# Row gathers through DRAM for the expert tiles, and the results' stores on ScalarE's queue, in a two-layer kernel

## Chip, cores and metric

One core of a Trainium2 chip. The metric is the device time of one execution in microseconds (us), the median of several runs.

## The reference

Two residual layers on x of 4 sequences x 512 tokens x 512 features, all in float32. The first is causal attention (32 query heads and 8 key/value heads of 16, rotary positions) multiplied by a SiLU-gated mixture of experts; the second is a long convolution (an S4 kernel) multiplied by a SiLU-gated linear layer. The change is in the experts of the first layer:

```python
logits = x @ W_gate + b_gate
_, top_idx = jax.lax.top_k(logits, TOP_K)          # TOP_K = 2 of 8 experts
y_all = relu(einsum('bsd,edh->bseh', x, W_e) + b_e)
y = take_along_axis(y_all, top_idx[..., None], axis=2).mean(axis=2)
...
x = x + attention(layernorm(x)) * silu(y)
```

## The kernel before

It runs in three stages. Stage a normalises x, writes the normalised rows to DRAM (`xn_rows`, 2048 rows of 512 floats = 2 KB), projects q, k, v and the gate, and stores the turned high and low parts of q and k to DRAM (`turned_parts`). The routing then sorts the 4096 (token, expert) choices into 39 tiles of 128 rows, one expert to a tile (`MT` = 39; some rows are padding). Stage b runs attention and, between its pieces, the expert products. Stage c gathers each token's two result rows, and runs the second layer.

Stage b goes over 32 groups g = 8 b + h: sequence b and key/value head h (four query heads each). The order on each engine is written out by hand:

- TensorE (PE), `pe_b`, `go`: for each group the first scores of the next group (`scores_1`, L1609, for the row maxima), the second scores of this one (`scores_2`, L1635 and L1638), the value products (`values`, L1662), and quarters of expert tiles or of output projections (`quarters`, L1690 and L1701). The value products of a group go over four diagonal positions in the order 0, 2, 3, 1: position 0 after scores 6 and 7, then the turn of the maxima (L1646), `scores_1` n = 0 and 1 of the group after the next, and, after a gap of quarters, positions 2, 3 and 1.
- VectorE (DVE), `dve_b`, `go`: masks the first scores and takes their maxima (L1409), turns them to rows (`maxima_rows`, L1432), normalises, and turns the gathered expert rows (`expert_x`, L1477) at two places of a group: slot 0 ahead of `maxima_rows`, slot 1 at the group's end.
- ScalarE (ACT), `act_b`, `go`: the exponentials (L1532), the Relu of a finished expert tile (`expert_y`, L1542), and one of the two small DMAs of the row maxima (L1326).
- GpSimd (POOL), `pool_b`, `go`: the causal selects of a group's four diagonal blocks (L1343, in the order 0, 2, 3, 1), and the gathers (L1356). A value product of position j waits for the select of its block.
- SyncE (SP), `sp_b`, `go`, issues DMAs in order: the stores of finished expert tiles (L1779, each waiting for its Relu), the row maxima of the next group (L1326, waiting for L1432), and in odd groups g the stacks of groups g+3 and g+4: `load_stacks`, 12 DMAs of q and k parts (L1319, L1320).

An expert tile's 128 rows lie in SBUF as quarters: partition 32 c + r holds, in its n-th block of 128 floats, quarter c of the row of slot 32 n + r, so that one 32 x 32 block transpose (L1477) makes the left operands of the expert product. Before, four gathers make this layout, one to a block n: 128 pieces of 512 bytes each, with indices 4 token + c (`slots_i`, made by 16 small products in `pe_tokens`, L1199, and three operations in `dve_rows`, L1148 to L1152). `gathers()` gives them out to three slots of a group (after the selects 0, 2 and 1), at most three to a slot; those of tile m wait until tile m-2 is turned:

```python
if m > 1:
    e.wait_ge(m_xt, m - 1)
...
for n in of_quarters:
    e.indirect_dma_start(xg[m % 2][:, n * P:(n + 1) * P], None, xn_q, ...)
```

A group has two or three such gathers to a slot where tiles are due; a pattern of eight groups repeats, as the output projections take four of the 14 units of work.

Of the kernel before, what the change touches and what calls it, by code (L numbers as in the profile page):

```python
# [101 lines left out]
def gathers():  # L102

    waiting, at = [], {}
    for g in range(NB * KV):
        for slot in range(3):
            if slot == 0:
                ready = TURNS.get((*divmod(g - 1, KV), 1), ())
            else:
                ready = TURNS.get((*divmod(g, KV), 0), ()) if slot == 2 else ()  # L110
            waiting += [(m + 2, n) for m in ready if m + 2 < MT for n in range(KB)]
            at[(*divmod(g, KV), slot)], waiting = waiting[:3], waiting[3:]
    assert not waiting
    return at


GATHERS = gathers()


COLS = {}  # L120
_at = 0
for _name, _n in (("ident", P), ("half", 1), ("eps", 1), ("minus", 1), ("mask", S), ("tri", P), ("cos", TPB * 8), ("sin", TPB * 8), ("s4", 16),
                  ("lower", E * E), ("i128", NT), ("i128m", MT + 1), ("tile", MT), ("iota", P), ("tilenum", TOPK * NT), ("part", 1), ("sel", E), ("quarter", 1)):
    COLS[_name] = (_at, _at + _n)
    _at += _n
# [4 lines left out]
def constants():  # L130

    c = np.zeros((P, NCONST), np.float32)

    def put(name, a):
        c[:, COLS[name][0]:COLS[name][1]] = np.asarray(a, np.float32).reshape(-1, COLS[name][1] - COLS[name][0])

    p = np.arange(P)
    put("ident", np.eye(P))
    put("mask", np.where(np.arange(S)[None, :] - (S - P) > p[:, None], NEG, 0.0))
    put("tri", p[:, None] < p[None, :])  # L140
    freq = (np.float32(1.0) / np.float32(10000.0) ** (np.arange(0, HD, 2, dtype=np.float32) / np.float32(HD))).astype(np.float32)
# [12 lines left out]
    put("part", p)  # L154
    put("half", -0.5)
    put("eps", EPS)
    put("minus", -1.0)
    put("quarter", p // 32)
# [59 lines left out]
def build(nc, x_d, wq_d, wk_d, wv_d, wo_d, wg_d, bg_d, we_d, be_d, lam_d, p_d, q_d, vct_d, ct_d, bp_d, dd_d,  # L218
          step_d, wft_d, sc_d, bf_d, const_d, dft_d, out_d):
    ctx = ExitStack()  # L220
    with ctx:
# [14 lines left out]
        y_d = nc.dram_tensor("expert_rows", [MT * P, D], F32).ap()  # L236
        kpad_d = nc.dram_tensor("s4_taps_rows", [P, P + D], F32).ap()
# [4 lines left out]
        xn_q = xn_d.rearrange("n (i f) -> (n i) f", f=P)  # L242
# [29 lines left out]
        slots_i = sb("slots_i", [P, KB, MT], U32)  # L272
# [134 lines left out]
        of_slot, turned_tokens = bank[4][:, 0:2 * MT], bank[4][:, P:P + KB * MT]  # L407
# [56 lines left out]
        def dve_a(e, st):  # L464
# [151 lines left out]
            dve_rows(e, st)  # L616
# [365 lines left out]
        def pe_a(e):  # L982
# [75 lines left out]
            pe_tokens(e)  # L1058
# [84 lines left out]
        def dve_rows(e, st):  # L1143
# [49 lines left out]
        def pe_tokens(e):  # L1193

            t = nc.tensor
            e.wait_ge(r_tokens, 1)
            for n in range(KB):
                for k in range(KB):
                    i = t.matmul(turned_tokens[32 * k:32 * (k + 1), n * MT:(n + 1) * MT], ident[:, 32 * n:32 * (n + 1)],  # L1199
                                 eid_f, start=True, stop=True, skip_group_check=True)  # L1200
            i.then_inc(r_turned, 1)

# [11 lines left out]
        OT_END = used[0]  # L1214
        xg = [take([P, D])]
# [34 lines left out]
        m_xt, m_y, m_ye, r_turned = sem("m_xt"), sem("m_y"), sem("m_ye"), sem("r_turned")  # L1250
        m_x, m_st = sems("m_x", 2), sems("m_st", 2)
# [76 lines left out]
        def pool_b(e, st):  # L1328
# [29 lines left out]

            def go(b):
                for h in range(NG):  # L1360
# [8 lines left out]
                    next_gather(b, h, 1)  # L1369
# [4 lines left out]
                    if (b, h) == (0, 0):  # L1374
                        gather(0)
                        gather(1)
                    next_gather(b, h, 2)

            def next_gather(b, h, slot):

                for m, n in GATHERS[b, h, slot]:
                    gather(m, (n,))
# [51 lines left out]
        def dve_b(e, st):  # L1434
# [37 lines left out]
            def expert_x(m):  # L1472

                e.wait_ge(m_x[m % 2], 16 * KB * (m // 2 + 1))
# [60 lines left out]
        def act_b(e):  # L1535
            a = nc.scalar

            def expert_y(m):
# [3 lines left out]
                a.activation(yo[:, m % 2, :], bank[7], ACT.Relu).then_inc(m_ye, 1)  # L1542

# [230 lines left out]
        def sp_b(e):  # L1774
            def stores(b, h, *gaps):
                for kind, m in ended(b, h, *gaps):
                    if kind == "x":
                        e.wait_ge(m_ye, m + 1)
                        e.dma_start(y_t[m], yo[:, m % 2, :]).then_inc(m_st[m % 2], 16)  # L1779
# [17 lines left out]
            TABLE = {1: (0,), 2: (1,), 3: (2, 3), 4: (4, 5), 5: (6, 7)}  # L1797

            def transform(b, h):

                for n in TABLE.get(h, ()) if b == NB - 1 else ():
# [4 lines left out]
                    c, k = divmod(n, KB)  # L1806
                    e.dma_start(dft[c][:, k, :], dft_d[c, k * P:(k + 1) * P]).then_inc(c_dft, 16)
# [435 lines left out]
```

## Time and profile before

| what | us |
|---|---|
| runs | 667.33, 670.75, 672.5; median 670.75 |
| the profiled execution | 668.65 |
| its span, first to last instruction | 666.8 |
| stage b, about | 129 to 565 |
| PE / DVE / ACT / POOL busy | 621.4 / 552.2 / 287.4 / 348.9 |
| expert tiles, quarter gathers, results' stores | 39, 156, 39 |

In the rows, an instruction is named by its line, engine, operation and tiles, out<-in; the tiles `xg`, `xgt`, `yo`, `pt` and others are parts of `arena`. PE is the matmul, PEld the weight load. A wait is put down to what ended it. "SPq" and "ACTq" are DMA issues of these engines; the time of such a row is the issue, not the transfer. "DMA a<-b" in the chain is the time from an issue until the landing that released the next step.

### The profile page before, as it was taken

The page shows a single profiled execution, that of the slowest core. Times are in us where ns is not written, and L with a number is a line of the kernel's source. Part 1 is how long each engine was busy: PE and PEld are TensorE (multiplying, and loading weights), DVE is VectorE, ACT ScalarE, POOL GpSimd, SP SyncE. Part 2 cuts the span into 40 slices and gives each one's busy share as a digit, 9 for nine tenths or more (in the row PEclk, how much of TensorE's full clock was granted, in tenths as well). Part 3 has the DMA queues.
Part 4 walks back from the last instruction along what each step waited for, and adds up shares of the span by engine and source line. Part 5 has one row for each costly group of instructions (what it writes and reads, how often), then busy time and mean ns, then how long its engine had stood idle before and what let it go on. Part 6 is the DMA issues. An engine that isn't in the chain of part 4 may idle for free.

```text
span 666.8 us, 12332 instructions
## 1 busy us (share of the span) xinstructions
PE 621.4 (93%) x3548; PEld 340.4 (51%) x3574; DVE 552.2 (83%) x1790; ACT 287.4 (43%) x535; POOL 348.9 (52%) x481
## 2 busy tenths in 40 slices
PE   8999999798989999989999999999999999799997
PEld 5888784343433434434443343433444343388886
DVE  6698999669978888979888798897889875789994
ACT  4353225234434444534444444443445344344441
POOL 3777542537666734467473256755326615476620
PEclk9999999569999999999999999999999999899999
DMA  8699989447568454272753617647155428669842
GB/s 268 148 335 268 338 225 179 70 72 185 103 179 156 105 105 73 46 134 85 119 103 67 92 38 122 123 98 128 37 101 97 149 70 242 137 149 216 220 99 79
DMA packets 55567, 92.67 MB, mean 139 GB/s; under 512 B 10328, under 2 KB 23320, under 8 KB 55504
## 3 DMA queue, kind: packets, MB, share of 16 engines
q1 hardware_dynamic: 41890, 66.45, 42.7%
q0 software_dynamic: 8576, 18.62, 13.1%
q10 hardware_dynamic: 5038, 6.84, 4.3%
q8 instruction: 29, 0.48, 0.3%
q14 instruction: 34, 0.28, 0.2%
HBM read 61.93 MB, written 29.43 MB: 137 GB/s over the span
## 4 chain that ended last, share of the span: by engine, by line
PE 52%; DVE 20%; DMA 12%; SPq 6%; issue 6%; POOL 3%; ACT 1%; ACTq 0%; POOLq 0%; DVEq 0%
PE bank L1690 11%; DVE bank L1409 10%; PE bank L1024 8%; DMA qt<-turned_parts 6%; PE bank L1609 6%; PE bank L2163 6%; PE bank L1662 5%; PE bank L1701 4%; PE bank L2168 4%; DMA w_e<-expert_rows,slots 2%; SPq L1320 2%; PE bank L1635 2%; SPq L1319 2%; DMA arena<-xn_rows,slots_i 2%; DVE arena L1409 2%
## 5 line engine op out<-in xcount | busy, mean ns | idle before, releaser
L1409 DVE CUSTOM_DVE_ANT_0 bank<-bank,cst 128x384 f32<-128x384 f32 (+3 forms) x512 | 234.5, 520 | 47.6 <-PE bank L1609 45.2
L1532 ACT ACTIVATE arena<-bank 128x512 f32<-128x512 f32 x320 | 171.5, 599 | 183.5 <-PE bank L1635 141.8
L1356 POOL DMA_INDIRECT arena<-xn_rows,slots_i x156 | 149.7, 959 | 55.3 <-issue 33.5
L1343 POOL TENSOR_SCALAR_AFFINE_SELECT arena<-arena 128x512 f32<-128x512 f32 x128 | 81.4, 656 | 162.7 <-ACT arena L1532 162.4
L1690 PE MATMUL bank<-w_e,arena 128*128 x312 | 161.0, 622 | 4.3 <-issue 4.0
L1609 PE MATMUL bank<-kt,qt 48*128 48x512 f32 (+1 forms) x496 | 113.8, 346 | 8.5 <-DVE arena L1409 4.9
L1609 PEld LDWEIGHTS bank<-kt,qt 48*128 48x128 f32 x496 | 72.3, 192 | 89.5 <-DVE arena L1409 54.6
L1662 PE MATMUL bank<-arena 128*32 128x512 f32 (+3 forms) x1024 | 86.9, 453 | 4.6 <-ACT arena L1532 3.5
L1635 PE MATMUL bank<-qt,kt 50*128 50x512 f32 x256 | 90.1, 459 | 0.2 <-ACT arena L1532 0.2
L1690 PEld LDWEIGHTS bank<-w_e,arena 128*128 128x128 f32 x312 | 53.9, 192 | 57.1 <-issue 54.3
L1409 DVE DVE_READ_ACCUMULATOR2_ANT arena<- 128x1 f32 x512 | 71.0, 139 | 0.0
L1701 PE MATMUL bank<-w_proj,arena 128*128 128x512 f32 x128 | 66.5, 627 | 1.3 <-DVE arena L1459 1.3
L856 POOL TENSOR_TENSOR s_tok<-arena 128x256 f32<-128x256 f32 (+1 forms) x64 | 33.5, 555 | 26.6 <-DVE arena L543 21.2
L1024 PE MATMUL bank<-proj_high,xh 128*128 128x264 f32 (+1 forms) x128 | 46.0, 359 | 0.6 <-DVE xl L524 0.6
L1662 PEld LDWEIGHTS bank<-arena 128*32 128x32 f32 x1024 | 24.7, 110 | 42.5 <-issue 21.9
L1635 PEld LDWEIGHTS bank<-qt,kt 50*128 50x128 f32 x256 | 42.8, 189 | 4.3 <-ACT arena L1532 3.1
L1542 ACT ACTIVATE arena<-bank 128x512 f32<-128x512 f32 x39 | 23.4, 600 | 49.4 <-PE bank L1690 49.4
L1024 PE MATMUL bank<-proj_low,xh 128*128 128x264 f32 (+1 forms) x128 | 43.5, 340 | 0.0
L1024 PE MATMUL bank<-proj_high,xl 128*128 128x264 f32 (+1 forms) x128 | 43.2, 338 | 0.0
L1701 PEld LDWEIGHTS bank<-w_proj,arena 128*128 128x128 f32 x128 | 20.8, 188 | 28.7 <-issue 26.9
L1477 DVE STREAM_TRANSPOSE arena<-arena 128x512 f32<-128x512 f32 x39 | 27.6, 708 | 7.4 <-DMA arena<-xn_rows,slots_i 5.6
L1913 POOL DMA_INDIRECT w_e<-expert_rows,slots x16 | 27.3, 1707 | 9.6 <-DMA w_e<-expert_rows,slots 6.1
(171 smaller groups left out, 928.7 us busy)
## 6 DMA issues: line engine op xcount, KB each, us to landing
qt<-turned_parts SPq DMA_DIRECT2D x96, 128.0 KB
turned_parts<-qk_parts SPq DMA_DIRECT2D x8, 1280.0 KB, 6.8
expert_rows<-arena SPq DMA_DIRECT2D x39, 256.0 KB, 5.9
w_e<-in_L_ffn_W_e ACTq DMA_DIRECT2D x24, 256.0 KB, 6.1
kt<-turned_parts SPq DMA_DIRECT2D x96, 64.0 KB, 6.1
arena<-in_L_attn_x SPq DMA_DIRECT2D x16, 256.0 KB, 6.1
xn_rows<-arena SPq DMA_DIRECT2D x16, 256.0 KB, 6.0
w_e<-in_L_attn_x SPq DMA_DIRECT2D x16, 256.0 KB, 4.2
```

The source lines that it names most:

```text
L856: i = g.tensor_tensor(o[:, :, :, c, :], xc[:, :, :, c, :], xs[:, :, :, 1 - c, :], op)
L1024: i = t.matmul(out[u % 2][:, 0:n], x[:, u % 2, k, :], w[part][:, k, :], start=(k == 0 and x is xh and part == 0), stop=(k == KB - 1 and pa ...
L1343: g.affine_select(out=diag, in_=diag, compare_op=ALU.is_ge, fill=0.0, base=0, pattern=[[0, 2], [0, HALF], [1, P]], channel_multiplier=-1). ...
L1356: e.indirect_dma_start(xg[m % 2][:, n * P:(n + 1) * P], None, xn_q, bass.IndirectOffsetOnAxis(ap=slots_i[:, n, m:m + 1], axis=0)).then_inc ...
L1409: i = v.tensor_tensor_reduce(out=part, in0=part, in1=const("mask")[:, S - w:], scale=1.0, scalar=LOWEST, op0=ALU.add, op1=ALU.max, accum_o ...
L1532: nc.scalar.activation(pt[:, s, first:second + 1:second - first].rearrange("p c r q -> p c (r q)"), s2_bank(b, h, n).rearrange("p (c x) -> ...
L1609: i = t.matmul(s1_bank(b, h, n)[:, at:at + w], stack[rows, x if r is None else r, q * P:w], kt[rows, h // 2 % 2, h % 2, 0:w], start=(x == ...
L1635: i = t.matmul(to, keys(j), queries[:, q:q + 2], start=True, stop=True)
L1662: i = nc.tensor.matmul(bank[4][VW * r:VW * (r + 1), j * P:], vb[:, j, h, :], pt[:, r // HALF, at:at + TPB - j, r % HALF, :], start=(j == O ...
L1690: i = t.matmul(bank[7], xgt[:, m % 2, k * P:(k + 1) * P], w_e[:, ex[m], k, :], start=False, stop=(k == KB - 1))
L1701: i = t.matmul(bank[to], ot[:, (b * PAIRS + k) % (PAIRS + 1), u, :], wo[:, k, :], start=(k == 0), stop=(k == KB - 1))
L2163: i = t.matmul(bank[2 + u % 2][:, :], x[:, u % 2, k, :], (w_high, w_low)[part][:, k, :], start=(k + n == 0), stop=(k + n == KB + 1))
```

## The change

- One gather a tile, of whole rows (128 x 2 KB), into a new buffer `xr` (two, in the place of the last sequence's token tiles 2 and 3). SP then stores the tile to DRAM in quarters (`x_quarters`, 512 pieces of 512 bytes) and loads it back (`x_rows`, 128 rows of 2 KB), which gives the layout of before. The rows' order in the tile changes for that (`iota`); `pe_tokens` goes, and `dve_rows` is one copy.
- The gather of tile m waits for the store of tile m-2 (`m_xs`), the store for its gather (`m_x`), the load for its store and for the turn of tile m-2.
- `rows_plan()` gives the places: the load of tile m stands at a place one turn after tile m-2's, its store two places ahead of the load, its gather a slot ahead of the store. SP has two places in a group: place 0 ahead of the row maxima, place 1 after them and after `load_stacks`; at each, loads go ahead of stores. POOL has slot 0 (after select 0) and slot 2 (after select 1).
- By this plan, behind the stack loads of groups 3, 5, 11, 13, 19 and 21 SP issues at place 1 one load and one store (tiles 6 and 8; 10 and 11; 16 and 18; 20 and 21; 26 and 28; 30 and 31), and at slot 0 of the group that follows, ahead of selects 2, 3 and 1, POOL gathers the tile that waits for this store (10, 13, 20, 23, 30, 33). In group 1 the load is that of tile 2, with the stores of tiles 3 and 4 behind it, and tile 5 is gathered in slot 2 of group 1.
- ACT waits for its own Relu and issues the results' store, which SP did before.
- The loads of the last two pieces of the transform table (n = 6 and 7) go to groups 29 and 30, as their place is `xr`; before, both were in group 29.

```diff
+def rows_plan():
+    gathered, stored, loaded = {}, {}, {}
+    places = {m: (b * KV + h, slot) for (b, h, slot), tiles in TURNS.items() for m in tiles}
+    for m in range(MT):
+        g, slot = places[m - 2] if m > 1 else (0, 1)
+        q = 2 * g + 1 if slot == 0 else 2 * (g + 1)
+        loaded.setdefault(divmod(q, 2), []).append(m)
+        q -= 2 if m > 3 else 1
+        stored.setdefault(divmod(q, 2), []).append(m)
+        gathered.setdefault((q // 2, 0) if q > 1 and q % 2 else (max(q // 2 - 1, 0), 2), []).append(m)
+    return gathered, stored, loaded
...
-    put("iota", p[None, :])
+    put("iota", (p % KB * 32 + p // KB)[None, :])
...
+        x_d2 = nc.dram_tensor("gathered_rows", [MT, P * D], F32).ap()
+        x_rows, x_quarters = x_d2.rearrange("m (q n) -> m q n", q=P), x_d2.rearrange("m (c p f) -> m p c f", c=KB, p=P)
...
-            e.wait_ge(r_turned, 1)
-            quarters = compared[:, 0:KB * MT]
-            v.tensor_scalar(quarters, turned_tokens, float(KB), None, ALU.mult).then_inc(dve_steps, st.one())
-            e.wait_ge(dve_steps, st.count())
-            v.tensor_scalar(quarters, quarters, const("quarter"), None, ALU.add).then_inc(dve_steps, st.one())
-            e.wait_ge(dve_steps, st.count())
-            v.tensor_copy(slots_i.rearrange("p t m -> p (t m)"), quarters).then_inc(r_slot_rows, 1)
+            e.wait_ge(r_tokens, 1)
+            v.tensor_copy(slots_i[:, :], eid_f).then_inc(r_slot_rows, 1)
...
+        xr = [s_tok[:, NB - 1, u] for u in (2, 3)]
...
-            def gather(m, of_quarters=range(KB)):
+            def gather(m):
                 if m > 1:
-                    e.wait_ge(m_xt, m - 1)
+                    e.wait_ge(m_xs[m % 2], 16 * (m // 2))
...
-                for n in of_quarters:
-                    e.indirect_dma_start(xg[m % 2][:, n * P:(n + 1) * P], None, xn_q,
-                                         bass.IndirectOffsetOnAxis(ap=slots_i[:, n, m:m + 1], axis=0)).then_inc(m_x[m % 2], 16)
+                e.indirect_dma_start(xr[m % 2], None, xn_d, bass.IndirectOffsetOnAxis(ap=slots_i[:, m:m + 1], axis=0)).then_inc(m_x[m % 2], 16)
...
-                e.wait_ge(m_x[m % 2], 16 * KB * (m // 2 + 1))
+                e.wait_ge(m_xl[m % 2], 16 * (m // 2 + 1))
...
                 a.activation(yo[:, m % 2, :], bank[7], ACT.Relu).then_inc(m_ye, 1)
+                e.wait_ge(m_ye, m + 1)
+                e.dma_start(y_t[m], yo[:, m % 2, :]).then_inc(m_st[m % 2], 16)
...
+            def shuffles(b, h, place):
+                for m in LOADED.get((b * NG + h, place), ()):
+                    e.wait_ge(m_xs[m % 2], 16 * (m // 2 + 1))
+                    if m > 1:
+                        e.wait_ge(m_xt, m - 1)
+                    if m == 1:
+                        e.wait_ge(m_be, 9)
+                    e.dma_start(xg[m % 2], x_rows[m]).then_inc(m_xl[m % 2], 16)
+                for m in STORED.get((b * NG + h, place), ()):
+                    e.wait_ge(m_x[m % 2], 16 * (m // 2 + 1))
+                    e.dma_start(x_quarters[m], xr[m % 2].rearrange("p (c f) -> p c f", c=KB)).then_inc(m_xs[m % 2], 16)
...
-                    stores(b, h, 0, 1)
+                    shuffles(b, h, 0)
                     if b * NG + h + 1 < NB * NG:
                         maximum_rows(e, *next_group(b, h, 1), 0)
-                    stores(b, h, 2)
                     if h % 2 and b * NG + h + 3 < NB * NG:
                         load_stacks(e, *next_group(b, h, 3))
-                    stores(b, h, 3, 4)
+                    shuffles(b, h, 1)
...
-            TABLE = {1: (0,), 2: (1,), 3: (2, 3), 4: (4, 5), 5: (6, 7)}
+            TABLE = {1: (0,), 2: (1,), 3: (2, 3), 4: (4, 5), 5: (6,), 6: (7,)}
...
+                    if n >= 6:
+                        e.wait_ge(m_xs[n % 2], 16 * ((MT + 1 - n % 2) // 2))
```

## Rows read from the trace of the kernel before

**Rows 1.** The page: busy us, share of the span and instructions of each engine.
```profile
PE 621.4 (93%) x3548; PEld 340.4 (51%) x3574; DVE 552.2 (83%) x1790; ACT 287.4 (43%) x535; POOL 348.9 (52%) x481
```

**Rows 2.** Windows: us, then busy us (x instructions) of PE, PEld, DVE, ACT, POOL; PEclk; DMA share; GB/s.
```profile
150.00:545.00 395.00, 370.03 (x2148) 158.99 (x2169) 338.83 (x1272) 178.78 (x338) 212.05 (x262) 1.00 0.53 106
...
273.00:286.00 13.00, 12.13 (x75) 5.43 (x76) 12.01 (x42) 5.42 (x11) 6.30 (x8) 1.00 0.08 23
...
286.50:298.40 11.90, 11.74 (x72) 5.00 (x71) 9.76 (x40) 6.27 (x12) 7.90 (x9) 1.00 0.95 134
```

**Rows 3.** Waits, whole span: us in total, times, longest us.
```profile
DVE arena L1477 <- DMA arena<-xn_rows,slots_i: 5.6, 3, 2.6
...
PEld bank L1609 <- DMA qt<-turned_parts: 4.2, 6, 1.3
...
PE bank L1662 <- POOL arena L1343: 1.1, 1, 1.1
```

**Rows 4.** Quarter gathers on the page; whole-row gathers of the results by their line.
```profile
L1356 POOL DMA_INDIRECT arena<-xn_rows,slots_i x156 | 149.7, 959 | 55.3 <-issue 33.5
...
L1905 POOL DMA_INDIRECT w_e<-expert_rows,slots x16: 947/1014/1510, 554.1 to 630.6; - x16
...
DMA to landing us min/median/max: 3.4/4.3/6.1
```

**Rows 5.** Chain that ended last: start us, us, what; stack loads, a gather, value products.
```profile
181.26 8.08 DMA arena<-xn_rows,slots_i
...
209.15 7.39 DMA qt<-turned_parts
...
218.49 1.43 PE bank L1662 x24
...
291.69 7.84 DMA qt<-turned_parts
...
302.69 0.85 PE bank L1662 x8
...
402.87 7.43 DMA qt<-turned_parts
...
413.29 0.85 PE bank L1662 x8
```

**Rows 6.** DMA issues of 209.5 to 210 and 291.9 to 292.5: KB each, us to landing.
```profile
expert_rows<-arena SPq DMA_DIRECT2D x1, 256.0 KB, 7.8
...
expert_rows<-arena SPq DMA_DIRECT2D x1, 256.0 KB, 7.5
```

**Rows 7.** Chain that ended last, around the routing: start us, us, what.
```profile
116.22 0.46 PE bank L1199 x32
...
116.70 0.33 DVE arena L1148
...
117.06 0.32 DVE arena L1150
```

**Rows 8.** Timeline of SP, 179 to 181: start us, us, then idle before it.
```profile
180.00 0.43 SPq L1320 DMA_DIRECT2D qt<-turned_parts  x1
...
180.47 0.42 SPq L1779 DMA_DIRECT2D expert_rows<-arena  x1
```

**Rows 9.** The page: GB/s in 40 slices of the span.
```profile
GB/s 268 148 335 268 338 225 179 70 72 185 103 179 156 105 105 73 46 134 85 119 103 67 92 38 122 123 98 128 37 101 97 149 70 242 137 149 216 220 99 79
```

**Rows 10.** Timeline of DVE and POOL, 173 to 190.
```profile
173.11 0.70 DVE L1477 STREAM_TRANSPOSE arena<-arena 128x512 f32<-128x512 f32 x1
...
174.55 0.94 POOL L1356 DMA_INDIRECT arena<-xn_rows,slots_i  x1 [1.41 <-DVE arena L1477]
...
187.70 1.23 POOL L1343 TENSOR_SCALAR_AFFINE_SELECT arena<-arena 128x512 f32<-128x512 f32 x2
```

**Rows 11.** Timeline of SP and PE, groups 1 and 2.
```profile
147.51 0.42 SPq L1320 DMA_DIRECT2D qt<-turned_parts  x1
...
155.09 1.07 PE L1662 MATMUL bank<-arena 128*32 128x512 f32 x8
```

More of the change, by code:

```diff
@@ L99 @@
 TURNS = turns()
[L102 to L117, printed above, removed]
+def rows_plan():
[9 more added lines that the diff above has]
+    return gathered, stored, loaded
+GATHERED, STORED, LOADED = rows_plan()
 COLS = {}
@@ L122 @@
 for _name, _n in (("ident", P), ("half", 1), ("eps", 1), ("minus", 1), ("mask", S), ("tri", P), ("cos", TPB * 8), ("sin", TPB * 8), ("s4", 16),
-                  ("lower", E * E), ("i128", NT), ("i128m", MT + 1), ("tile", MT), ("iota", P), ("tilenum", TOPK * NT), ("part", 1), ("sel", E), ("quarter", 1)):
+                  ("lower", E * E), ("i128", NT), ("i128m", MT + 1), ("tile", MT), ("iota", P), ("tilenum", TOPK * NT), ("part", 1), ("sel", E)):
     COLS[_name] = (_at, _at + _n)
@@ L157, in constants @@
     put("minus", -1.0)
-    put("quarter", p // 32)
     put("sel", np.arange(E)[None, :] == p[:, None] % 32)
@@ L241, in build @@
         out_t = out_d.rearrange("b (t p) d -> (b t) p d", p=P)
-        xn_q = xn_d.rearrange("n (i f) -> (n i) f", f=P)
         xn_t = xn_d.rearrange("(n p) d -> n p d", p=P)
@@ L271, in build @@
         slots = sb("slots", [P, TOPK, NT], U32)
-        slots_i = sb("slots_i", [P, KB, MT], U32)
+        slots_i = sb("slots_i", [P, MT], U32)
         eid_i = sb("eid_i", [1, MT], I32)
@@ L406, in build @@
         ahead_of, count_of = bank[4][:, 0:P], bank[4][:, P:P + E]
-        of_slot, turned_tokens = bank[4][:, 0:2 * MT], bank[4][:, P:P + KB * MT]
+        of_slot = bank[4][:, 0:2 * MT]
         ON_DVE = TOPK * NT // 2
@@ L615, in dve_a @@
             maxima(e, 0, 1, 2)
-            dve_rows(e, st)
+            dve_rows(e)
             maxima(e, 0, 1, 3)
@@ L1057, in pe_a @@
             turn_qk(NB - 1, 2)
-            pe_tokens(e)
             scores(e, (4, 5), (0, 1), (4, 5), (0, 0))
@@ L1141, in dve_tokens, with dve_rows @@
             v.tensor_tensor(eid_f, eid_f, of_slot[:, 0:MT], ALU.add).then_inc(r_tokens, 1)
-        def dve_rows(e, st):
+        def dve_rows(e):
             v = nc.vector
-            e.wait_ge(r_turned, 1)
-            quarters = compared[:, 0:KB * MT]
-            v.tensor_scalar(quarters, turned_tokens, float(KB), None, ALU.mult).then_inc(dve_steps, st.one())
-            e.wait_ge(dve_steps, st.count())
-            v.tensor_scalar(quarters, quarters, const("quarter"), None, ALU.add).then_inc(dve_steps, st.one())
-            e.wait_ge(dve_steps, st.count())
-            v.tensor_copy(slots_i.rearrange("p t m -> p (t m)"), quarters).then_inc(r_slot_rows, 1)
+            e.wait_ge(r_tokens, 1)
+            v.tensor_copy(slots_i[:, :], eid_f).then_inc(r_slot_rows, 1)
         def dve_experts(e, st):
@@ L1191, in pe_back @@
             i.then_inc(r_back, 1)
[L1193 to L1201, printed above, removed]
         qt = parts("qt", [P, 2, 2, HALF, S], "arena", 0)
@@ L1249, in build @@
         b_p, b_s = sem("b_p"), sem("b_s")
-        m_xt, m_y, m_ye, r_turned = sem("m_xt"), sem("m_y"), sem("m_ye"), sem("r_turned")
-        m_x, m_st = sems("m_x", 2), sems("m_st", 2)
+        m_xt, m_y, m_ye = sem("m_xt"), sem("m_y"), sem("m_ye")
+        m_x, m_xs, m_xl, m_st = sems("m_x", 2), sems("m_xs", 2), sems("m_xl", 2), sems("m_st", 2)
         NJ = len(BLOCKS)
@@ L1368, in go @@
                     select(b, h, 2)
-                    next_gather(b, h, 1)
                     if (b, h) == (NB - 1, NG - 1):
@@ L1373, in go @@
                     select(b, h, 1)
-                    if (b, h) == (0, 0):
-                        gather(0)
-                        gather(1)
                     next_gather(b, h, 2)
             def next_gather(b, h, slot):
-                for m, n in GATHERS[b, h, slot]:
-                    gather(m, (n,))
+                for m in GATHERED.get((b * NG + h, slot), ()):
+                    gather(m)
             values(0)
@@ L1774, in sp_b @@
         def sp_b(e):
[L1775 to L1779, printed above, removed]
+            def shuffles(b, h, place):
[9 more added lines that the diff above has]
+                    e.dma_start(x_quarters[m], xr[m % 2].rearrange("p (c f) -> p c f", c=KB)).then_inc(m_xs[m % 2], 16)
             def go(b):
                 for h in range(NG):
-                    stores(b, h, 0, 1)
+                    shuffles(b, h, 0)
                     if b * NG + h + 1 < NB * NG:
                         maximum_rows(e, *next_group(b, h, 1), 0)
-                    stores(b, h, 2)
                     if h % 2 and b * NG + h + 3 < NB * NG:
                         load_stacks(e, *next_group(b, h, 3))
-                    stores(b, h, 3, 4)
+                    shuffles(b, h, 1)
                     transform(b, h)
```

## The prediction

> **What bounds the kernel now.** I read the page first, then the stages, the waits, and last the chain. The busy line [rows 1] shows TensorE busy for 621.4 of 666.8 us and VectorE for 552.2; GpSimd (POOL) is at 52%, ScalarE (ACT) at 43%. In the attention stage TensorE (PE) is busy for 370.0 of 395 us, the DMA engines for 53% of it [rows 2]. So PE is the bound there, in one fixed order, and what stops PE is paid in full; work taken from POOL is worth only what PE or VectorE (DVE) waits for POOL. The waits say how little: PE waited once for a causal select of POOL, 1.1 us; DVE waited three times for a gathered tile, 5.6 us in all; PE (its weight loads, in PE's order) waited six times for the stacks (the loads of q and k parts), 4.2 us [rows 3]. The 156 gathers cost POOL 149.7 us [rows 4], but that time is covered.
>
> The point to see is the time of the stacks. While the 12 transfers of one stack load are in flight the DMA engines are 95% busy; in the 13 us before it they are at 8% [rows 2]. The chain goes through these loads: the last transfer is issued at 209.15, 291.69 and 402.87 and releases PE 7.39, 7.84 and 7.43 us later [rows 5]. I call this release S (216.54, 299.53, 410.30). A 256 KB store issued on SP right behind a stack load lands with it, not before it: issued near 209.6 and 292.2 it took 7.8 and 7.5 us [rows 6], so it landed at S+0.9 and S+0.1. What SP issues behind the stacks arrives behind them.
>
> **The change, part by part.** The sum stands against the profiled execution, 668.65 us (span 666.8 and 1.85 around it); the median of the runs shown is 670.75, that is 2.1 more.
>
> *(a) Routing.* The turn of the token numbers goes: 0.46 us of PE (32 small matmuls), then two of three DVE operations, 0.33 and 0.32, all on the chain between 116.22 and 117.38 [rows 7]. The copy behind them stays. Gain 1.2 us; if DVE or the DMAs behind it are late anyway it is 0, and more than the piece, 1.4, it can't be. I take 1.2.
>
> *(b) POOL.* 156 gathers of 959 ns become 39. The nearest row for one whole-row gather is that of the results' rows, also 128 rows of 2 KB: 1014 ns [rows 4]. So 40 us instead of 150. POOL is not on PE's path but for 1.1 us: I count 0 (bounds -1.1 and 0).
>
> *(c) DVE's waits for gathered tiles.* The three waits, 5.6 us, lie in groups 4, 12 and 20, where tiles 6, 16 and 26 are turned (slot 0) and their last quarter was gathered at the head of the same group. Now these tiles come by a load that SP issues directly behind a stack load (place 1 of groups 3, 11, 19), so at S+0.1 to S+0.9, about when the last quarter came before: in group 12 PE itself waits until S = 299.53. Only in group 4 is there something to win: the quarter issued at 181.26 arrived after 8.08 us [rows 5], at 189.34, while the last transfer of that stack load is issued at 180.00 [rows 8], which with 7.4 us puts S at 187.4 and the load of tile 6 near 188. Gain 1.0; bounds 0 and 5.6.
>
> *(d) POOL's new wait, behind the stacks.* A gather of tile m+2 overwrites the buffer that tile m's store reads, and waits for this store. In groups 4, 6, 12, 14, 20 and 22 the store in question is the second transfer behind a stack load (after one load of a tile). The first lands at S+0.1 to S+0.9; the second adds 256 KB, 0.8 us at the fastest slice of the page, 338 GB/s [rows 9]: S+0.9 to S+1.7, I take S+1.3. POOL stands at this gather (slot 0), and behind it are queued the selects of that group's diagonal blocks 2, 3 and 1, for which PE's last value products wait. After the release: 0.74 us until POOL starts (the turn at 173.11 ended at 173.81, the gather that waited for it began at 174.55), 0.95 for the gather, 1.23 for two selects and 0.62 for the third [rows 10]: 3.5 us, so the last select ends at S+4.8. The last eight value matmuls take 0.85 us more [rows 5], with 0.1 for the wait: PE is through at S+5.75. Before, it was through at 219.92, 303.54 and 414.14 [rows 5], that is S+3.4, S+4.0 and S+3.8. Lost: 2.4, 1.7, 1.9; groups 14 and 22 follow the pattern of group 6, 2.4 each. In group 4 PE's last values ran late anyway, 0. Sum 10.8 us. If such a store lands 3 us sooner the term is 0; if it lands one transfer later (0.8), five groups pay 4 more.
>
> *(e) The same wait at the start.* Tile 5's gather (slot 2 of group 1) waits for tile 3's store, second behind the stack load whose last issue is at 147.51. With 7.4 us for the stacks, S is 154.9 and the store is there at 156.2; the gather runs from 156.9 to 157.9, the first select of group 2 behind it ends at 158.5, and PE's first values of group 2, which began at 155.09, begin at 158.6 [rows 11]. Loss 3.5 us, bounds 0 and 4.5; DVE can't make it good, as PE is the one that is late here.
>
> *(f) Results' stores on ACT's queue.* Before, those that fell into a stack load were held back on SP and went behind it. Now they are issued at once, in the middle of it. With the DMA engines at 95% [rows 2] their 256 KB, 0.8 us at 338 GB/s, must come from the stacks. In the six groups where PE waits for the stacks, some 8 stores fall into the loads by the plan (one or two tiles end in each): +6.4 us. Against it, in the same groups the gathers of slots 0 and 1, two or three quarters of a tile, fall behind the stacks instead of beside them: about 0.5 each, -3. Elsewhere the stacks have a little slack. I take +3; bounds -3 and 16 (some 20 of the 39 stores at 0.8).
>
> A rule speaks on this term. The Trainium skill, page "DMA: Bandwidth & Descriptors", section "Queues, rings and completion order", says that each DMA engine goes round between the queues for which it has work, a packet at a time. By it a store in ACT's queue takes turns with the stacks and delays them by its whole length, so that (f) would be +3.4 and the sum as below; if instead a queue were served to its end, (f) would be -3 and the sum 6 us smaller. The stores behind the stacks on one queue [rows 6] agree with it as far as they go; two queues side by side are not separated by a row here.
>
> *(g) ACT.* 39 times ACT waits for its own Relu and issues a DMA; on SP the issue took 0.42 us [rows 8]. That is 39 x 0.5 = 20 us on an engine that idles 57% of the time [rows 1]; queued behind it are the next exponentials, and for these PE's second scores wait. They have three banks, so that 0.5 us reaches PE only in part. I take +1, bounds 0 and 6.
>
> *(h) Nothing for the rest.* The store and load add 512 KB a tile, 20 MB, where the DMA engines stand at 8% [rows 2]; what of it isn't covered is in (d). SP's waits for a gather's landing (up to 6.1 us after its issue [rows 4]) lie before its next row-maxima issue, half a group later. The two last transform loads move up to one group later and are wanted in the last group: 0, at most 2.
>
> Sum: -1.2 - 1.0 + 10.8 + 3.5 + 3 + 1 = +16.1 us: 684.75 against 668.65, 686.9 against the median.
>
> **Rivals.** *No blocking.* The stores pass the stacks, so that POOL's selects keep their lead. It decides at S-1: with 3.5 us for the gather and the selects, a store that has landed by then lets PE's last values begin at S+2.5, as in group 6 before. For: the gathers' rows are in other buffers and nothing but the shared queue ties the store to the stacks. Against: the stores that went behind the stacks [rows 6]. Then (d) and (e) vanish: -1.2 - 1.0 + 3 + 1 = +1.8, 672.6, not slower by what counts.
>
> *The waits go.* The gather waits go (5.6), the stacks, with fewer small pieces beside them, come in time (4.2), and the routing piece goes (1.2): -11.0, 659.8. For: all three are in the profile. Against: tiles 6, 16 and 26 come behind the stacks, which only moves the wait.
>
> *Contention in full.* (f) at 16 with (d) and (e) as worked out: +29, 700.
>
> **How the numbers follow.** Forecast 0.58 (its own range 678 to 696), no blocking 0.25, waits gone 0.12, contention 0.05. A measurement of this kernel tells about 1% (6.7 us) from no change. Faster by more than that: the third case, 0.12; same: the second, 0.25; slower: 0.63. The range from 662 to 699 reaches over the second case and to the edges of the other two.
>
> **What would show it.** Right: POOL's gather line falls to about 40 us; in the waits a gather of POOL ended by a DMA out of the gathered buffer, some 6 times, 5 to 8 us long; PE's value products (L1662 of before) waiting for POOL's selects, some 10 to 14 us against 1.1; in groups 6, 14 and 22 the values ending near S+5.7. PE's wait for the stacks at 4 us or more. Wrong: values without a wait for POOL; stores landing before the stacks; DVE never waiting for a tile, and groups 4, 12 and 20 as short as the others. If PE waits for ACT's exponentials instead, (g) was too small.

## The result and the profile after

The changed kernel took 684.96 us (median of 10 runs, 677.71 to 688.0) against 670.99 us for the kernel before (10 runs, 667.33 to 673.21): a ratio of 1.0192, with a 95% interval from 1.0156 to 1.0228. It is slower by 1.9%. Executions fall into a faster and a slower state, and ratios, here and below, are of the means of the faster ones, so that the run of 688.0 us counts in the median and not in the ratio. Its profiled execution took 682.84 us with a span of 681.1; that of before had 668.65 and 666.8, so the two traces differ by 14.3 us of span, and all sums below are made against these.

The page comes first, here its busy line and two groups of instructions:

```profile
PE 627.3 (92%) x3516; PEld 339.1 (50%) x3542; DVE 554.2 (81%) x1788; ACT 290.1 (43%) x535; POOL 237.8 (35%) x364
...
L1339 POOL DMA_INDIRECT s_tok<-xn_rows,slots_i x39 | 37.2, 954 | 76.9 <-DMA gathered_rows<-s_tok 41.9
...
L1642 PE MATMUL bank<-arena 128*32 128x512 f32 (+3 forms) x1024 | 90.6, 462 | 17.9 <-POOL arena L1327 17.7
```

POOL has been relieved as intended: 39 gathers and 37.2 us in place of 156 and 149.7 [rows 4], its busy time 237.8 us against 348.9 [rows 1]. A gather of whole rows costs what a quarter of them did, 954 ns against 959. But PE gained nothing by that. The value products (L1642, which is L1662 of before) now stand 17.7 us waiting for POOL's selects, and the gathers themselves stand 41.9 us waiting for a store of gathered rows. The waits of the changed kernel say it by event (us in total, times, longest us):

```profile
POOL s_tok L1339 <- DMA gathered_rows<-s_tok: 41.9, 8, 11.2
...
PE bank L1642 <- POOL arena L1327: 17.7, 12, 4.4
...
PEld bank L1589 <- DMA qt<-turned_parts: 3.4, 4, 1.3
...
DVE arena L1455 <- DMA arena<-gathered_rows: 1.3, 2, 0.9
```

Against [rows 3]: PE's wait for POOL rose from 1.1 to 17.7 us; its wait for the stacks fell from 4.2 to 3.4; VectorE's wait for a gathered tile fell from 5.6 to 1.3. So the two waits that were seen before did shrink, and a third, larger one took their place.

The chain that ended last, in group 6 (start us, us, what), shows how it arises:

```profile
208.92 0.44 SPq L1304
...
209.46 0.39 SPq L1763
...
209.89 8.49 DMA gathered_rows<-s_tok
...
219.12 0.94 POOL s_tok L1339
...
220.07 0.81 POOL arena L1327
...
221.02 2.87 PE bank L1642 x24
```

SyncE issues the last piece of the stacks at 208.92, then at 209.46 the load of a tile (L1763), then the store of the next one. This store lands 8.49 us later, behind everything that was issued before it. Only then can the gather that overwrites its buffer start (219.12; 0.74 us after the landing), then the selects, then PE's last 24 value products. The timeline (start us, us, engine, line; in brackets the idle time before it and what ended it) shows it from POOL's and PE's side, in group 2 and group 6, and from PE's alone in groups 14 and 22:

```profile
152.62 0.95 POOL L1339 DMA_INDIRECT s_tok<-xn_rows,slots_i  x1 [11.24 <-DMA gathered_rows<-s_tok]
...
154.37 1.94 PE L1642 MATMUL bank<-arena 128*32 128x512 f32 x8 [4.44 <-POOL arena L1327]
...
219.12 0.94 POOL L1339 DMA_INDIRECT s_tok<-xn_rows,slots_i  x1 [8.59 <-ACT arena L1510]
220.07 2.16 POOL L1327 TENSOR_SCALAR_AFFINE_SELECT arena<-arena 128x512 f32<-128x512 f32 x3
...
221.02 2.87 PE L1642 MATMUL bank<-arena 128*32 128x256 f32 x24 [2.78 <-POOL arena L1327]
...
337.69 1.02 PE L1642 MATMUL bank<-arena 128*32 128x256 f32 x16 [1.82 <-POOL arena L1327]
...
451.22 1.01 PE L1642 MATMUL bank<-arena 128*32 128x256 f32 x16 [1.78 <-POOL arena L1327]
```

In the row at 219.12 the releaser is read as ScalarE's exponential, which had long been done; the chain above names the one that came last, the store. (The waits put four gathers, 30.4 us, down to ScalarE, so that the 41.9 us are not all of POOL's standing.) Three selects run without a gap behind that gather (2.16 us): their exponentials were all done by then. PE stands 2.78 us for them, 4.44 in group 2, and 1.82 and 1.78 in groups 14 and 22.

To see where the 14.3 us lie I cut both traces at the row-maxima copies of VectorE, one to a group (L1432 of before, L1410 after), and compared the stretches between them:

| stretch | before, us | change, us |
|---|---|---|
| start to group 0 | | +0.4 |
| group 0 to 1 | 27.25 | -4.1 |
| 2 to 3 | 16.81 | +4.65 |
| behind groups 4, 12, 20 | 45.80 in three | -4.0 |
| behind groups 5, 7, 13, 15, 21, 23 | 79.53 in six | +19.6 |
| behind groups 9, 17, 25 | | -1.6 |
| behind group 31, to the end | | +1.1 |
| all others | | -1.7 |

The six stretches with +19.6 are those in which the value products of groups 4, 6, 12, 14, 20 and 22 end.

### The profile page after: what moved, and what is told of

Read it like the earlier page. It is cut to its first block, busy times and chain, and to the rows that moved or that the text cites. A ratio compares the mean times of both kernels' runs of the same rounds, so it can differ in the third digit from the quotient of the medians.

```text
span 681.1 us, 12154 instructions
## 1 busy us (share of the span) xinstructions
PE 627.3 (92%) x3516; PEld 339.1 (50%) x3542; DVE 554.2 (81%) x1788; ACT 290.1 (43%) x535; POOL 237.8 (35%) x364
## 4 chain that ended last, share of the span: by engine, by line
PE 52%; DVE 19%; DMA 10%; SPq 6%; issue 5%; POOL 5%; ACT 1%; ACTq 0%; POOLq 0%; DVEq 0%
PE bank L1670 12%; DVE bank L1387 9%; PE bank L1023 8%; PE bank L1589 6%; PE bank L2151 6%; PE bank L1642 6%; DMA gathered_rows<-s_tok 5%; PE bank L1681 4%; PE bank L2156 4%; SPq L1304 2%; PE bank L1615 2%; SPq L1303 2%; DMA w_e<-expert_rows,slots 2%; DVE arena L1387 2%; POOL arena L1327 2%
## 5 line engine op out<-in xcount | busy, mean ns | idle before, releaser
L1642 PE MATMUL bank<-arena 128*32 128x512 f32 (+3 forms) x1024 | 90.6, 462 | 17.9 <-POOL arena L1327 17.7
L1339 POOL DMA_INDIRECT s_tok<-xn_rows,slots_i x39 | 37.2, 954 | 76.9 <-DMA gathered_rows<-s_tok 41.9
L1642 PEld LDWEIGHTS bank<-arena 128*32 128x32 f32 x1024 | 24.6, 111 | 58.1 <-issue 39.4
L1455 DVE STREAM_TRANSPOSE arena<-arena 128x512 f32<-128x512 f32 x39 | 27.5, 706 | 6.2 <-PE bank L1670 4.1
L538 DVE TENSOR_TENSOR arena<-bank,cst 128x128 f32<-128x128 f32 (+1 forms) x63 | 27.1, 473 | 4.9 <-PE bank L1023 4.5
```

Source lines behind the costliest of these rows:

```text
L1339: e.indirect_dma_start(xr[m % 2], None, xn_d, bass.IndirectOffsetOnAxis(ap=slots_i[:, m:m + 1], axis=0)).then_inc(m_x[m % 2], 16)
L1642: i = nc.tensor.matmul(bank[4][VW * r:VW * (r + 1), j * P:], vb[:, j, h, :], pt[:, r // HALF, at:at + TPB - j, r % HALF, :], start=(j == O ...
```

## The experiments

The theory: POOL's gather waits for a store that is queued behind a stack load, and the selects queued behind the gather make PE late; nearly all of the loss is in that. The first rival: the extra traffic, above all the results' stores that now go out in the middle of a stack load, takes the time from the transfers, and POOL's wait only shows it. The second: moving the results' stores to ScalarE costs its exponentials, and so PE. Each run below has its ratio to the kernel before as that ran beside it: 672.14 us (median) beside the first four, 672.33 beside the last three.

**A third buffer.** The gather of tile m now waits for the store of tile m-3, which is long done. Everything else, the traffic too, stays as in the changed kernel, but that a third piece of the transform table now waits for a buffer.

```diff
-        xr = [s_tok[:, NB - 1, u] for u in (2, 3)]
+        xr = [s_tok[:, NB - 1, u] for u in (1, 2, 3)]
...
-                if m > 1:
-                    e.wait_ge(m_xs[m % 2], 16 * (m // 2))
+                if m > 2:
+                    e.wait_ge(m_xs[m % 3], 16 * (m // 3))
```

> The changed kernel with three row buffers instead of two (token tiles 1, 2 and 3 of the last sequence), so that the gather of tile m waits for the store of tile m-3, which has long landed; nothing else is different. Theory (POOL stands at a gather behind the stacks and the selects stand behind it): the waits of POOL for the gathered rows' store (41.9 us) and of the value products for POOL (17.7 us) go, the stretches between the maxima rows of groups 2, 5, 7, 13, 15, 21 and 23 come back to those of before, about 24 us less than the changed kernel: 661, faster than the kernel before. Rival (the added DMA traffic and the results' stores slow the stacks and the tiles): PE then waits for the stacks or DVE for tiles instead, and the time stays above 675.

It took 668.65 us, a ratio to the kernel before of 0.9939 (0.9909 to 0.9968). Its waits:

```profile
PEld bank L1589 <- DMA qt<-turned_parts: 2.9, 3, 1.2
...
PE bank L1589 <- DMA qt<-turned_parts: 2.3, 3, 1.0
...
PE bank L1642 <- POOL arena L1327: 1.5, 1, 1.5
```

and POOL's timeline in group 6:

```profile
208.42 0.95 POOL L1339 DMA_INDIRECT s_tok<-xn_rows,slots_i  x1 [0.15 <-issue]
210.64 0.64 POOL L1327 TENSOR_SCALAR_AFFINE_SELECT arena<-arena 128x512 f32<-128x512 f32 x1 [1.27 <-ACT arena L1510]
212.17 1.23 POOL L1327 TENSOR_SCALAR_AFFINE_SELECT arena<-arena 128x512 f32<-128x512 f32 x2 [0.89 <-ACT arena L1510]
```

The gather starts 0.15 us after the select before it, and the selects wait for their exponentials again, not for a DMA. No gather's wait is ended by a store any more, and PE's wait for POOL is back from 17.7 to 1.5 us; group 2 has +0.45 in place of +4.65, and the six stretches +5.6 in place of +19.6. With all of the traffic still there, one wait less turns 1.9% slower into 0.6% faster. That decides between theory and first rival. The time expected was lower, about 661: 5.6 us stay in the six stretches. Of these 2.2 lie behind group 15, where PE waits 1.0 us for the stacks and TensorE's clock stands at 1.2 GHz for 3.4 us from 324.9 on.

**Only the results' stores on ScalarE**, in the kernel before:

```diff
                 a.activation(yo[:, m % 2, :], bank[7], ACT.Relu).then_inc(m_ye, 1)
+                e.wait_ge(m_ye, m + 1)
+                e.dma_start(y_t[m], yo[:, m % 2, :]).then_inc(m_st[m % 2], 16)
...
-                    stores(b, h, 0, 1)
...
-                    stores(b, h, 2)
...
-                    stores(b, h, 3, 4)
```

> The kernel before with one part of the change alone: ScalarE issues the results' stores behind its own Relu, SP none; gathers as before. Theory: this part costs little, +1 to +4 (672 to 675), with PE's wait for the stacks up from 4 to 6 us or less. Rival (contention in full, stores beside the stacks): +8 or more, with PE's wait for the stacks over 10 us.

It took 674.82 us, 1.0029 (1.0003 to 1.0055). The waits that could have grown:

```profile
PEld bank L1611 <- DMA qt<-turned_parts: 6.6, 7, 1.6
...
DVE arena L1477 <- DMA arena<-xn_rows,slots_i: 6.0, 4, 3.0
...
PE bank L1664 <- POOL arena L1343: 1.8, 1, 1.8
```

The wait for the stacks is 6.6 us where it was 4.2 [rows 3]. So by itself this part costs 0.3%, some 2 us. The 8 us or more of a rival are not there, neither by the stacks nor by ScalarE: the weight loads of the value products wait 8.0 us for its exponentials, 10.5 in the kernel before.

**The changed kernel with these stores back on SyncE.**

```diff
-                e.wait_ge(m_ye, m + 1)
-                e.dma_start(y_t[m], yo[:, m % 2, :]).then_inc(m_st[m % 2], 16)
...
                     shuffles(b, h, 0)
+                    stores(b, h, 0, 1)
...
+                    stores(b, h, 2)
...
                     shuffles(b, h, 1)
+                    stores(b, h, 3, 4)
```

> The changed kernel with the results' stores back on SP, at the places of before (the row gathers, stores and loads stay changed). Theory: the loss is that of the gathers' wait, so the time stays within 1% of the changed kernel, 680 to 690. Rival (the stores on ScalarE's queue carry a good part of the loss): 676 or less.

It took 677.65 us, 1.0077 (1.0035 to 1.0119). That is below the time expected, above the rival's 676, and about 7 us below the changed kernel: more than I had given to a part that costs 2 us alone. Its waits tell why:

```profile
POOL s_tok L1339 <- DMA gathered_rows<-s_tok: 51.8, 11, 7.4
...
PE bank L1640 <- POOL arena L1327: 14.1, 13, 2.4
...
PEld bank L1587 <- DMA qt<-turned_parts: 0.7, 1, 0.7
```

The wait for the stacks falls to 0.7, but so does the wait for POOL, from 17.7 to 14.1. From a group's row maxima to the start of POOL's gather it now takes 14.44 us in the mean of the six groups, against 15.28 in the changed kernel: 0.84 us sooner (0.8 to 2.0 sooner in five of them, 0.5 later in group 4). The stretch of group 2 grows by 1.3 us, in place of 4.65. The DMA issues of the stack load of group 6 (KB each, median us from issue to landing) show the same. In the changed kernel, in the window from 204.7 to 209.8, ScalarE's store is in flight with the stacks:

```profile
qt<-turned_parts SPq DMA_DIRECT2D x5, 128.0 KB, 5.9
kt<-turned_parts SPq DMA_DIRECT2D x5, 64.0 KB, 5.6
expert_rows<-arena ACTq DMA_DIRECT2D x1, 256.0 KB, 7.0
arena<-gathered_rows SPq DMA_DIRECT2D x1, 256.0 KB, 7.3
```

With the stores on SyncE, in the same place of the group (205.5 to 210.6), it is not:

```profile
qt<-turned_parts SPq DMA_DIRECT2D x5, 128.0 KB, 4.8
kt<-turned_parts SPq DMA_DIRECT2D x5, 64.0 KB, 4.6
arena<-gathered_rows SPq DMA_DIRECT2D x1, 256.0 KB, 6.1
```

So a store on ScalarE's queue does take its share from the stacks, 1.2 us at the load behind them in this group. It hurts because POOL's gather, and so PE, waits for the transfer behind them. The Trainium skill says in "DMA: Bandwidth & Descriptors", section "Queues, rings and completion order", that a DMA engine takes turns between its queues, a packet at a time; the 7.3 against 6.1 us agree with that.

**The gather behind the selects.** The gather of slot 0 is issued behind the last select of its group, so that the store may be late without holding the selects; still two buffers:

```diff
                     select(b, h, 0)
-                    next_gather(b, h, 0)
...
                     select(b, h, 1)
+                    next_gather(b, h, 0)
                     next_gather(b, h, 2)
```

> The changed kernel with POOL's gather of slot 0 put behind the group's last select (so that no select stands behind it), two buffers as they are. Theory: the wait of the gather stays in length or grows smaller but holds up no value products of groups 4, 6, 12, 14, 20 and 22; about 19 us less: 664 to 668; the wait in group 2 (a gather of slot 2) stays, some 4 to 5 us. Rival (the stores behind the stacks hold up the tiles themselves): DVE waits for tiles or SP for gathers, and the time stays above 678.

It took 672.46 us, 1.0024 (0.9985 to 1.0063): not to be told from the kernel before, 1.7% better than the changed kernel by the two ratios, but some 5 us above the time expected. Its waits:

```profile
POOL s_tok L1339 <- DMA gathered_rows<-s_tok: 27.5, 8, 7.1
...
PEld bank L1589 <- DMA qt<-turned_parts: 5.7, 6, 1.7
...
PE bank L1642 <- POOL arena L1327: 2.9, 2, 1.8
```

A gather still waits for a store eight times, 27.5 us in all, but PE waits for POOL only twice, 2.9 us. So POOL's waiting as such costs PE little; what costs is what stands behind it in POOL's order. The wait in group 2, which I had expected to stay at 4 to 5 us, is 1.1. Of the shortfall the trace shows the waits for the stacks, 5.7 us in place of 3.4, with the clock at 1.2 GHz for 3.4 us behind two of them (from 438.9 and 520.8), and 2.1 us more from group 0 to 1 than in the changed kernel, to which the next experiment comes.

**The routing piece put back** into the changed kernel (16 small products and the two operations of VectorE), as work whose result nobody reads:

```diff
                 turn_qk(NB - 1, 2)
+            pe_tokens(e)
...
-            e.wait_ge(r_tokens, 1)
+            e.wait_ge(r_turned, 1)
+            quarters = compared[:, 0:KB * MT]
+            v.tensor_scalar(quarters, turned_tokens, float(KB), None, ALU.mult)...
+            v.tensor_scalar(quarters, quarters, const("part"), None, ALU.add)...
```

> The changed kernel with the removed piece of the routing put back as work that nobody reads: the 16 small products and the two DVE operations, on the same chain. Theory (the piece costs its own length): the stretch from the maxima rows of group 0 to those of group 1 grows by 1.2 us from 23.15, to 24.4. Rival (the piece also decides how early TensorE's clock falls to 1.2 GHz): it grows by 3 to 4 us, with the granted clock falling near 119 instead of 125. The whole time moves by no more than a run differs from the next.

It took 688.34 us, 1.0252 (1.0208 to 1.0297), an interval that overlaps that of the changed kernel. The stretch from group 0 to 1 took 26.47 us, against 23.15 in the changed kernel: 3.3 more, where the piece itself is 1.2. That is the figure of the rival, not of the theory. The rest goes with TensorE's clock: a granted clock of 1.00 is 2.4 GHz, one of 0.50 is 1.2. The windows of this run on either side of the place where the clock falls (us, busy us of PE, PEld, DVE, ACT, POOL, granted clock, DMA share, GB/s):

```profile
105.00:123.00 18.00, 15.54 (x149) 8.80 (x151) 16.87 (x40) 10.69 (x25) 4.00 (x7) 1.00 0.92 178
123.00:146.90 23.90, 21.40 (x89) 9.53 (x89) 18.20 (x72) 8.53 (x15) 8.68 (x11) 0.50 0.50 132
```

Those of the kernel with the gather behind the selects, which has no routing piece:

```profile
103.20:121.40 18.20, 16.09 (x124) 8.93 (x124) 17.39 (x45) 11.64 (x28) 3.99 (x7) 1.00 0.94 166
121.40:145.30 23.90, 21.52 (x87) 8.61 (x87) 17.14 (x64) 7.47 (x14) 8.73 (x11) 0.50 0.60 140
```

And those of the changed kernel:

```profile
102.40:125.50 23.10, 19.32 (x148) 10.17 (x149) 21.25 (x60) 13.26 (x30) 7.37 (x11) 1.00 0.96 155
125.50:139.10 13.60, 12.64 (x57) 6.12 (x58) 11.71 (x45) 5.71 (x10) 3.22 (x4) 0.50 0.57 169
```

Each first window begins about at the maxima of group 0. In the first two runs the clock falls to 1.2 GHz about 18 us after that, and the stretches are 26.47 us with the piece and 25.25 without: 1.2 us apart, the piece's own length. In the changed kernel the clock falls 5 us later, and the stretch is another 2.1 us shorter. Whether the clock falls at 18 or at 23 us is thus not a matter of the piece alone, since a kernel without it has the early fall as well. Still, in the traces of all nine kernels the three with the piece have the early fall (16.6 to 19.5 us behind the maxima of group 0, stretches of 26.35 to 27.25), and four of the six without it have the late one (22.6 to 23.2, stretches of 23.15 to 23.26): the piece may tip it, which is not shown.

**The gathered tiles ahead of the stacks.** SyncE issues the tile's load and store (place 1) ahead of the stack load:

```diff
                         maximum_rows(e, *next_group(b, h, 1), 0)
+                    shuffles(b, h, 1)
                     if h % 2 and b * NG + h + 3 < NB * NG:
                         load_stacks(e, *next_group(b, h, 3))
-                    shuffles(b, h, 1)
```

> The changed kernel with SP's place 1 ahead of the stack loads instead of behind them (loads and stores of the tiles first), two buffers. Theory (the store's landing behind the stacks is what POOL waits for): the store lands some 8 us sooner, the gathers' wait and the value products' wait for POOL fall to 2 us or less, and the stacks are issued about 1 us later with 0.5 MB ahead of them, so that PE waits for them 1 to 2 us more in each of six groups: 668 to 676. Rival (POOL's wait has another cause than the stacks ahead of the store): PE's wait for POOL stays near 17 us, and with later stacks the time goes to 690 or more.

It took 686.78 us, 1.02 (1.0143 to 1.0257), as slow as the changed kernel. Its waits:

```profile
POOL s_tok L1339 <- DMA gathered_rows<-s_tok: 25.1, 6, 7.5
...
PEld bank L1589 <- DMA qt<-turned_parts: 19.3, 9, 3.6
...
PE bank L1589 <- DMA qt<-turned_parts: 17.6, 9, 3.4
...
PE bank L1642 <- POOL arena L1327: 1.4, 1, 1.4
```

The half of my expectation that spoke of POOL came true: PE waits 1.4 us for its selects in place of 17.7. The time did not follow, since now PE waits nine times for the stacks, 17.6 us in all, up to 3.4 each, where I had expected 1 to 2 us more in each of six groups. With these waits the clock falls as well: between 150 and 545 us it stands at 1.2 GHz for 27 us in six stretches, which begin during such a wait or up to 1.7 us behind it, against 17 us in the changed kernel. (This trace is of the slowest of the four runs, 681.04 to 689.69.) This run is also the clearest warning about a single wait: two rows trade 16 us between them, and the total stands still.

**Third buffer and stores on SyncE together**: the edits of the first and third experiment.

```diff
-        xr = [s_tok[:, NB - 1, u] for u in (2, 3)]
+        xr = [s_tok[:, NB - 1, u] for u in (1, 2, 3)]
...
-                e.wait_ge(m_ye, m + 1)
-                e.dma_start(y_t[m], yo[:, m % 2, :]).then_inc(m_st[m % 2], 16)
...
+                    stores(b, h, 0, 1)
```

> Three row buffers and the results' stores back on SP at the places of before: the changed kernel without its two costs. Theory: the wait of the gathers costs some 16 us, as the three buffers alone showed, and the stores on ScalarE's queue cost a few more by slowing the stacks; PE's wait for the stacks falls below 1 us and the time to 662 to 666, faster than before by about 1%. Rival (the stores' place plays no part once the gathers don't wait): 668 to 670, as with three buffers alone.

It took 667.58 us, 0.9935 (0.9909 to 0.9961). Its waits:

```profile
PE bank L1640 <- POOL arena L1327: 1.9, 1, 1.9
...
DVE arena L1455 <- DMA arena<-gathered_rows: 0.9, 1, 0.9
...
PEld bank L1587 <- DMA qt<-turned_parts: 0.8, 1, 0.8
```

None of the waits that this study followed exceeds 1.9 us in all. PE's wait for the stacks fell below 1 us as expected, but not the time to 662 to 666: it is that of the third buffer alone within the intervals, as the rival had it. So once POOL no longer waits for a store, the place of the results' stores makes no difference that was measured; the 7 us that it made in the changed kernel came by way of POOL's wait. This version beats both kernels, the one before by 0.65% and the changed one by some 2.5%. The six stretches still hold 3.7 us more than before; what these are was not found.

## Why the prediction was right, and which terms missed

The forecast of 686.9 us, slower, by POOL's new wait, held: 684.96. That the sum came so near is partly luck. The terms that add time came to 24.3 us where 18.3 were forecast, those that save it to 9.9 with the rest, where 2.2 were forecast, and these two misses nearly cancel. Step by step, by its own terms:

| term | predicted, us | in the trace, us |
|---|---|---|
| (a) routing | -1.2 | -4.1 |
| (b) POOL's load | 0 | 0 |
| (c) VectorE's waits | -1.0 | -4.0 |
| (d) POOL's wait behind the stacks | +10.8 | +19.6 |
| (e) the same in group 2 | +3.5 | +4.65 |
| (f) results' stores | +3 | within (d) |
| (g) ScalarE | +1 | no sign (the second scores' weight loads wait 3.3 us for it, 3.1 before) |
| the rest | 0 | -1.8 |

The last line is what the other rows of the table of stretches add up to (+0.4, -1.6, +1.1, -1.7), and the column sums to the 14.3 of span.

**(d) and (e): the mechanism was right.** The rows foretold are there: eight gathers ended by a store, PE's wait for the selects at 17.7 us, and the third buffer, which takes away nothing but this wait, takes the loss with it. The size of (d) was too small. Counted against the row maxima of the next group, the last eight value products of the six groups start 1.7, 3.3, 1.7, 3.4, 1.8 and 2.7 us later than before (groups 4, 6, 12, 14, 20, 22), 14.6 in all. The prediction had 0, 2.4, 1.7, 2.4, 1.9 and 2.4. Groups 12, 20 and 22 fit; groups 6 and 14 are a microsecond worse; and group 4 is not free: its values ran late before because the turned tile came late, and when that went, the new wait took its place. The other 5.1 us of the 19.6 were in no term. The trace puts them in three of the six stretches: what the stretch gained beyond the lateness is 1.5, 1.5 and 2.0 us behind groups 6, 12 and 22, and 0.5, -0.2 and -0.1 behind groups 4, 14 and 20. The first three are those in which TensorE's clock fell to 1.2 GHz behind PE's wait: 0.1, 0.3 and 2.0 us behind its end. The windows show it for groups 6 and 12, and last for group 2:

```profile
213.00:221.00 8.00, 5.10 (x27) 1.80 (x27) 7.62 (x28) 3.00 (x6) 1.87 (x3) 1.00 0.99 250
221.00:224.50 3.50, 3.48 (x25) 1.26 (x26) 0.86 (x2) 0.00 (x0) 1.23 (x2) 0.51 0.48 139
...
302.00:306.40 4.40, 2.48 (x16) 0.88 (x15) 3.44 (x10) 1.08 (x2) 2.04 (x3) 1.00 0.86 276
306.40:309.80 3.40, 3.40 (x25) 0.96 (x18) 1.63 (x3) 0.00 (x0) 0.92 (x2) 0.50 0.56 192
...
152.80:159.60 6.80, 5.23 (x15) 1.39 (x15) 0.48 (x2) 0.60 (x1) 4.17 (x6) 0.50 0.78 187
```

PE is busy 5.10 of 8.00 us ahead of the fall in group 6, and then busy throughout, 3.48 of 3.50 us, at half the clock. The 24 value products of that group took 2.87 us there, against 1.43 before [rows 5]. By the two levels, work of 3.4 us at 1.2 GHz would be 1.7 at 2.4: an estimate, and about what each of the three stretches has too much. In the kernel with three buffers and the stores on SyncE, where PE does not wait there, the clock stays up in these groups; but no run held the wait and changed the clock alone, so this share is read from the trace and not shown by an experiment. The stretch of (e) grew by 4.65 us, just past the upper bound of its term, 4.5: PE waited 4.44 us, until 154.37; the clock fell at 152.8, during that wait, and stayed at 1.2 GHz for 6.8 us.

**(f): the price was right, its place wrong.** I had let the stores delay the stacks and PE wait for those. The stacks were delayed by what a store takes, as the DMA rows of group 6 show, and 0.84 us is also the mean delay of POOL's gather, beside the 0.8 us worked out beforehand. But PE's wait for the stacks fell from 4.2 to 3.4. The delay came out at the transfer that stands behind the stacks, and so in (d): without it the six stretches gain 16.0 us in place of 19.6. What POOL would wait for should have been the place to charge it.

**(a): too small, and its cause only half known.** The prediction said that more than the piece, 1.4 us, it could not be; 4.1 is beyond that. The piece is 1.2 us, as the prediction read it from the chain. The other 2.9 go with the clock at the head, which falls later in the changed kernel. Not settled: what decides when it falls there.

**(c): too small.** I had the loaded tiles land behind the stacks, where the last quarter had landed before. They came sooner. Before, the tile of slot 0 was turned 15.63, 14.41 and 13.85 us after the maxima of groups 4, 12 and 20; after the change at 12.93, 13.57 and 13.38, earlier by 2.7, 0.8 and 0.5, which is what these three stretches gained. In group 4 the load was issued 7.02 us after the maxima and landed 5.47 later, while the quarter that [rows 5] show at 181.26 had taken 8.08. The place right behind the last stack transfer is worth more than the prediction gave it; one transfer further back, at the store, it is worth much less.

**(b) and the gain of 112 us of POOL's time**: worth nothing to PE, as said. The rival without blocking falls with the waits; the rival in which the waits go is, in its mechanism, what the third buffer and the moved gather bring about, at 668.65 and 672.46 in place of 659.8; contention in full falls with the third buffer, which keeps the traffic.

## What to carry to other kernels

Relieving an engine that is not the bound gained nothing here, and a wait placed in its order can cost more than the work it saved: look at what is queued behind the waiting instruction, and at who waits for that. Two things made this change lose: a ring of two buffers whose release hung on a transfer queued behind a burst of loads, and the results' store that lengthened this burst; a third buffer cured both. And when one wait is removed by reordering a queue, read the waits of everything that is now one place further back: putting the store ahead of the stacks moved 16 us from one row to another and left the time as it was.

## What the runs showed of the hardware

An indirect gather of 128 rows occupied POOL for 954 ns with 2 KB a row and for 959 ns with 512 bytes: its cost here went by the instruction, not by its bytes.

In the changed kernel's attention stage, of a mean granted clock of 0.98, a wait of PE for POOL went with a stretch at 1.2 GHz in four groups (2, 6, 12 and 22, of 3.4 to 6.8 us) and with none in three (4, 14 and 20). The length of the wait alone does not tell which: 1.78 us in group 22 was followed by a fall, 1.82 us in group 14 was not. In groups 6, 12 and 22 the stretch grew by 1.5 to 2.0 us more than the lateness of the value products. Waits for the stacks went with falls too: one of 1.0 us with three buffers, and six of those with the gathered tiles ahead of the stacks. What decides it stays open.
